# A macaron kernel: the product for the values and the transposes of the second half's mixes change places

**Profile.** How to read it: one execution, slowest core, us unless ns; L and a number is a source line. 1 busy time by engine, 2 the same in 40 slices (tenths; PEclk the granted TensorE clock), 3 DMA queues, 4 the chain that set the end, 5 groups by cost and what they waited for, 6 DMA issues and landing times. The chain is left out here.

```text
span 3606.7 us, 73830 instructions
## 1 busy us (share of the span) xinstructions
PE 3437.2 (95%) x20391; PEld 1477.3 (41%) x20391; DVE 3121.7 (87%) x5376; ACT 2571.2 (71%) x5307; POOL 708.9 (20%) x1200
## 2 busy tenths in 40 slices
PE   6999999999999994999999997899999999999997
PEld 3333333333333332555555554333333333333332
DVE  5898989999989886788888887899898999999986
ACT  3777777777777773666666665577777777777774
POOL 1010110111101001544545443011111111110111
PEclk7899999999999997999999999799999999999998
DMA  5333343333433332222212122433333433334332
GB/s 118 67 73 74 70 76 70 76 75 71 76 70 75 71 76 82 51 48 49 49 48 50 48 50 53 71 76 74 72 72 73 75 74 74 72 72 75 71 73 56
DMA packets 209105, 247.47 MB, mean 69 GB/s; under 512 B 33610, under 2 KB 116062, under 8 KB 208990
## 3 DMA queue, kind: packets, MB, share of 16 engines
q1 hardware_dynamic: 208990, 246.07, 34.1%
HBM read 49.98 MB, written 8.27 MB: 16 GB/s over the span
## 5 line engine op out<-in xcount | busy, mean ns | idle before, releaser
L740 DVE TENSOR_REDUCE ffn_neg_max<-ffn_score 128x2 f32<-128x1024 f32 x1536 | 1834.2, 1210 | 181.3 <-PE ffn_score L555 165.3
L655 ACT ACTIVATE ffn_probs<-ffn_shifted 128x512 f32<-128x512 f32 x3072 | 1666.0, 597 | 439.4 <-PE ffn_shifted L571 433.8
L555 PE MATMUL ffn_score<-ffn_keys,ffn_queries 48*128 48x512 f32 x3072 | 1216.0, 466 | 9.2 <-DVE ffn_neg_max L740 7.5
L571 PE MATMUL ffn_shifted<-ffn_queries,ffn_keys 50*128 50x512 f32 x3072 | 1209.3, 464 | 7.7 <-DMA ffn_queries<-ffn_neg_rows 6.1
L555 PEld LDWEIGHTS ffn_score<-ffn_keys,ffn_queries 48*128 48x128 f32 x3072 | 506.6, 188 | 1006.7 <-issue 752.0
L585 PE MATMUL ffn_mix<-ffn_probs,ffn_values 128*32 128x512 f32 x6144 | 826.1, 610 | 0.0
L571 PEld LDWEIGHTS ffn_shifted<-ffn_queries,ffn_keys 50*128 50x128 f32 x3072 | 500.1, 187 | 117.9 <-ACT ffn_probs L655 106.8
L889 POOL TENSOR_TENSOR ffn_neg_parts<-ffn_neg_max,ffn_zero 128x8 fp32r<-128x8 f32 x384 | 76.8, 200 | 2281.2 <-DVE ffn_neg_max L740 2281.2
L776 DVE STREAM_TRANSPOSE ffn_neg_rows<-ffn_neg_parts 32x32 f32<-32x32 f32 x1536 | 304.7, 198 | 19.8 <-POOL ffn_neg_parts L891 1.2
L1563 DVE TENSOR_REDUCE a_neg_max<-a_score 128x2 f32<-128x256 f32 (+3 forms) x256 | 202.9, 817 | 95.3 <-PE a_score L1318 95.3
L1474 ACT ACTIVATE a_probs<-a_score,a_neg_max 128x128 f32<-128x128 f32 (+3 forms) x512 | 265.6, 538 | 22.9 <-DVE a_neg_max L1563 21.8
(11 more groups left out here) (140 smaller groups left out, 3527.8 us busy)
## 6 DMA issues: line engine op xcount, KB each, us to landing
ffn_queries<-ffn_q_parts SPq DMA_DIRECT2D x576, 128.0 KB, 3.8
ffn_keys<-ffn_k_parts SPq DMA_DIRECT2D x576, 128.0 KB, 3.8
a_q_swap<-a_q_raw SPq DMA_DIRECT2D x256, 64.0 KB, 2.0
a_k_swap<-a_k_raw SPq DMA_DIRECT2D x256, 64.0 KB, 2.0
ffn_w_qk<-folded_weights SPq DMA_DIRECT2D x96, 129.0 KB, 2.1
ffn_w_node<-folded_weights SPq DMA_DIRECT2D x96, 128.5 KB, 3.3
ffn_w_v<-folded_weights SPq DMA_DIRECT2D x96, 64.0 KB, 3.3
ffn_queries<-ffn_neg_rows SPq DMA_DIRECT2D x384, 8.0 KB
```

Of the source, the lines that this page charges most:

```text
L555: mm = pe.matmul(score_bank[i], q[rows, j % 4, i * P:(i + 1) * P].bitcast(F32R), k[rows, j % 4, :].bitcast(F32R), start=True, stop=True)
L571: pe.matmul(shifted_bank[i % 2][:, :], k[rows, h % 4, i * P:(i + 1) * P].bitcast(F32R), q[rows, h % 4, :].bitcast(F32R), start=True, stop= ...
L655: act.activation(probs[g][:, h % 4, i, :], shifted_bank[i % 2][:, :], ACT.Exp).then_inc(exp_done, 1)
L740: dve.tensor_reduce(neg_max[u % 2][:, col:col + 2], score_pair[p][:, :].rearrange("p (c k) -> p c k", c=2), AX.X, ALU.max, negate=True).th ...
```

**Old kernel.**

- time, median of 3: 3598.98 us (3593.33 to 3604.62)
- the profiled execution: 3608.47 us, span 3606.7 us
- TensorE busy: 3437.2 us (95%)
- VectorE busy: 3121.7 us (87%)
- ScalarE busy: 2571.2 us (71%)
- GpSimd busy: 708.9 us (20%)
- mean granted TensorE clock: 0.967 of full speed
- TensorE waits before the transposes of L509, whole run: 8.1 us, 2 times
- TensorE waits for ScalarE's exponentials before L571, whole run: 1.6 us, 4 times

**Computes.**

```python
def _mha(q, k, v, wq, wk, wv, wo):
    B, S, d = q.shape                      # S = 512 here, d = 128
    dh = d // H                            # H = 8, dh = 16
    qh = (q @ wq).reshape(B, S, H, dh)
    kh = (k @ wk).reshape(B, S, H, dh)
    vh = (v @ wv).reshape(B, S, H, dh)
    scores = jnp.einsum('bqhd,bkhd->bhqk', qh, kh) / jnp.sqrt(jnp.asarray(dh, q.dtype))
    attn = jax.nn.softmax(scores, axis=-1)
    ctx = jnp.einsum('bhqk,bkhd->bqhd', attn, vh).reshape(B, S, d)
    return ctx @ wo
...
for c in range(6):                         # per cell, 8 batch elements
    q = ew[c, 0] * (nodes[in_q] @ We[eq] + be[eq])
    k = ew[c, 1] * (nodes[in_k] @ We[ek] + be[ek])
    v = ew[c, 2] * (nodes[in_v] @ We[ev] + be[ev])
    o = _mha(q, k, v, Wq[c], Wk[c], Wv[c], Wo[c])
    nodes[c] = act_w[c] * o + q
...
x = x + 0.5 * ffn(layernorm(x))
x = x + attn(layernorm(x))
x = x + 0.5 * ffn(layernorm(x))
```

**Change tried.** The number of the head in which each of two jobs is done is swapped: the turn of the second half's mixes goes from head 1 to head 0, and the values' product from head 0 to head 1. On all engines the work that belongs to a job goes with it: ScalarE's copy of the values moves to head 1; VectorE's reciprocal and product of the turned mixes move to head 0. `mixed_out`, the loads of weights and the copy of the values' source stay where they are.

```diff
-        (JOB_V, JOB_TURN_1, JOB_CTX, JOB_NODE_Q, JOB_NODE_CTX, JOB_Q, JOB_TURN_0, JOB_K) = range(8)
+        (JOB_TURN_1, JOB_V, JOB_CTX, JOB_NODE_Q, JOB_NODE_CTX, JOB_Q, JOB_TURN_0, JOB_K) = range(8)
```

**Estimate beforehand.** TensorE was taken to set the pace in the changed blocks; heads 0 and 1 at 3.26 and 3.41 us, 6.67 instead of 6.51, gave 0.15 us times 96 steps, 14 us: 3613 us, range 3599 to 3631.

**Outcome.** Run time stayed within half a per cent, up by 0.34%.

| | before | after |
|---|---|---|
| time, median of 15 runs | 3604.62 us (3592.17 to 3614.86) | 3612.59 us (3606.03 to 3617.74) |
| the profiled execution | 3608.47 us, span 3606.7 us | 3614.71 us, span 3612.9 us |
| TensorE busy | 3437.2 us (95%) | 3427.4 us (95%) |
| VectorE busy | 3121.7 us (87%) | 3114.6 us (86%) |
| ScalarE busy | 2571.2 us (71%) | 2569.3 us (71%) |

The ratio of the times is 1.0034, with a 95% interval of 1.0024 to 1.0043: 9 to 15 us slower. The two medians alone differ by 8 us; the runs of the kernel before lie in two groups, 6 of them at 3592 to 3599 us and 9 at 3604 to 3615 us, so its median is the less sure of the two.

The account below looks back on a forecast made before the run.

Parts of the forecast that it names:

- TensorE's path through two heads: Blocks the change touches: TensorE sets the pace, head following head with hardly a gap; no work added, only order counts.
- The main cause: Head 0: first two exponentials, behind ScalarE's copy, end 1.79 us in; fourth shifted product goes at about 1.84 instead of 1.68.
- Which of two chains ends last: Head 0: transposes start some 0.2 us late behind ScalarE's copy, but the chain of exponentials ends last, at 1.79 us.
- The sum: Heads 0 and 1: about 3.26 and 3.41 us, 6.67 instead of 6.51; 0.15 us a step, times 96 steps 14 us.
- how much of it is the copy's: Head 0: exponentials run behind ScalarE's copy, moving the fourth shifted product from 1.68 to about 1.84 us.
- VectorE just in time: Head with the turn's two operations: VectorE's maxima still come just in time; if not, some 0.1 us a step more.
- The strongest way to a time that isn't slower: Late start and exponentials' wait coincide, ScalarE makes up the difference within the next head: about 3600 us; within 0.3%: 0.34.

Follow-up runs that it names:

- third kernel: Changed kernel without ScalarE's copy of the second half's mixes, VectorE's work on them cut, two ScalarE waits in the other order: 3597.29 us, one execution.

**Why the prediction was right.**

**That TensorE's path through two heads decides, and that the change adds no work.** Right. Over the 88 full steps the heads 2 to 7 kept their lengths (20.139 us before, 20.144 after, in the loop's steps); heads 0 and 1 together went from 573.2 to 587.1 us. That is 13.9 of the 14.3 us that the steps lost. The values' product costs 3.41 us in either head; the turn, which fitted into a head of 3.10 us as head 1, needs 3.28 us as head 0 in the loop and 3.19 us in the peeled steps.

**The main cause: as head 0 the short head meets a late ScalarE.** ScalarE copies the mixes at the beginning of head 0, from 0.23 to 0.83 us, and the first two exponentials run behind it. TensorE can't do the last of the head's four shifted products before they are through. In head 0 with the values' product nobody noticed: that product kept TensorE busy for longer (1.16 us instead of 0.66), and cutting the copy to one column in the kernel before left its two heads at 3.41 and 3.10 us. The shorter turn leaves the wait bare: the last shifted product went at 1.85 us into the head instead of 1.68. Taking the lateness of ScalarE away in the changed order, by leaving out the copy, turning round two of ScalarE's waits and cutting VectorE's work on the turned mixes, gave 3.105 and 3.409 us in the loop, the sum of before, 6.514 us. The order of the two jobs by itself therefore costs nothing in those steps. In the peeled steps it took less: without the copy and with VectorE's work cut, but the waits as they were, the heads took 3.106 and 3.405 us there, against 3.409 and 3.103 us before the change.

**Which of two chains ends last.** The prediction said that the turn would start 0.2 us late but that the exponentials would end last. Right: the turn started 0.88 us into the head instead of 0.66, and letting it read a copy one step old, so that it started at 0.66 us, left the head at 3.272 us in the loop and 3.191 us in the peeled steps, and the time at 3614 us (3603 us for the kernel before beside it). The turn's wait is hidden under that of the exponentials.

**The sum.** Predicted 6.67 us for the two heads instead of 6.51, 0.15 us a step, 14 us and 3613 us. Measured 6.687 us in the loop and 6.604 in the peeled steps, instead of 6.514 and 6.512: 0.173 us times 72 plus 0.092 us times 16 is 13.9 us. Two errors cancelled: the loop's steps lose a little more than was said, and the peeled ones, which the prediction didn't tell apart, half as much; it also multiplied by 96 steps, of which 88 are full, and rounded the difference of its own two sums, 0.16 us, to 0.15. Measured: 3612.59 us against 3604.62 us, ratio 1.0034 (1.0024 to 1.0043), that is 12 us. That 3613 us was met to the microsecond is luck: it was 14 us on top of 3598.98 us, the median of three runs of the kernel before, and over 15 runs that median is 3604.62 us, only 8 us below the changed kernel's.

**What the prediction had only in part: how much of it is the copy's.** It charged all of the delay of the exponentials to the copy. Leaving the copy out moved them from 0.71 to 0.62 us into the head, and head 0 from 3.278 to 3.191 us; the other 0.08 us went only when two of ScalarE's waits changed places, so that the wait for the shifted product sat on the exponential itself and not on a register instruction ahead of it; with the copy in place, turning the waits round gave 3.190 us by itself. In the loop half of the lateness is thus the copy and half the order of two waits, which was there before the change and cost nothing then: with the values' product in it, head 0 took 3.411 us in the loop and 3.409 us in the peeled steps.

**VectorE just in time.** Right, and close. With its two operations on the turned mixes cut to a fraction the changed kernel's steps took 2352.8 us instead of 2353.0. But whenever head 0 was made shorter, VectorE became the limit: head 1 rose from 3.409 to 3.440 us without the copy, and went back to 3.409 us when VectorE's work was cut as well.

**The strongest way to a time that isn't slower** was that the turn's late start and the wait for the exponentials fall together and the difference is made up in the next head. The first half happened, but it doesn't save anything, as the exponentials themselves are later; head 1 stayed at 3.41 us, so nothing was made up there: TensorE has no slack in it.

Why one wait is enough to stop both streams is seen in the timeline: the score product and the shifted product of a pair start in the same 0.01 us (813.56 and 813.57), and the next pair goes 0.34 us later. The Trainium skill (TensorE: Matmul & The Clock Gate, Part 3, on packing small matmuls) says that matmuls of few rows run at the same time in different row groups of the array, but stay in order. Here they have 48 and 50 rows, and where one waits the trace agrees: the shifted product's weight load waited and went at 815.41 us, and the load of the score product behind it followed at 815.42 us, as it did within 0.02 us in all 408 places of the changed kernel where such a load had waited for more than 0.1 us with a score product's behind it.

**What to carry to other kernels.**

Before a short job is moved to another slot, look at what the other engines do at the start of that slot: a long job hides a late partner, and a short one shows it, even when its own input is in time. Count such a move by the last wait in the slot (here the fourth shifted product for the second exponential) and not by the moved job's own wait, and tell the steps inside a loop from those written out. Where an instruction has two waits, see in the trace which of them sits on the instruction itself, and let that be the critical one; here that was the last of the two in the source inside the loop, and the first in the steps written out, so it has to be looked at in both kinds of steps.

**What the runs showed of the hardware.**

- A critical wait that sat on an instruction of its own ahead of ScalarE's exponential, and not on the exponential, cost 0.08 us in the loop, where it was a register instruction (0.62 us into the head instead of 0.54), and 0.06 us in the peeled steps, where it was a wait on a constant (0.60 us instead of 0.54). Which of two waits sat on the exponential changed with their order in the source, the opposite way in the two kinds of steps.
- A copy of 1 column instead of 512 took 0.17 us instead of 0.60 in the record, and leaving it out altogether gained hardly more: head 0 took 3.200 us in the loop with the short copy and 3.191 us without any.
- Leaving 96 instructions of ScalarE out of the program slowed the attention, which the edit didn't touch, by 13 to 17 us in two profiles (1042.0 and 1045.5 us, where the other eight have 1025.1 to 1037.3), with 4.1 to 4.5 us of idle time in which ScalarE waited for nothing, right behind its branch at the end of each round of the loop, where the trace also has packets of fetched instructions (90 instead of 60 in all, 30 of them inside that loop, where there were none). A third kernel with 90 packets had only 1.7 to 2.4 us there and lost nothing. That the fetch is what ScalarE waited for, and that it hangs on the place of the code, is argued from this and not shown; the time of a run can be misread by more than the effect that it is to show, and the length of the stage in question should be read beside it.
- The beginning, up to the first full step, took 118.0 to 127.8 us in the ten profiles. The granted clock in the first 130 us was 0.70 to 0.79, the lowest in the longest beginning and the highest in the shortest.
